# Scan inputs: where the projection is copied and its rows are turned within a half-turn

### What is the reference?

```python
xr, gate = jnp.split(x @ W_in.T, 2, axis=-1)          # 256 channels each
xr = xr + t_emb[:, None, :]
xc = silu(causal_conv4(xr) + b_conv)
xn = layernorm(xc) * ln_g + ln_b
Bm, Cm, dt = jnp.split(xn @ W_xproj.T, 3, axis=-1)    # 16 columns each
dt = jnp.tanh(dt @ W_dt.T + b_dt) * 0.01
Ad = 1.0 + dt * A
Bd = Bm * jnp.minimum(norm(xn), 1.0)
# the scan then takes Ad, Bd, xn, Cm; the gate goes through silu
```

### Which lines change?

The copy of the projection out of PSUM becomes a function of its own (`keep_proj`) and moves ahead of the other pair's silu on ScalarE. On TensorE the step product and the turns of B become `spread_steps` and move from the end of `project` to just behind the next `turn_conv`, ahead of `first`. On VectorE the product that writes bd and the decays (`finish`) moves behind the `normalize` that follows, ahead of that pair's next `convolve`; the clamp of the norm (`square_norm`) stays behind the convolution.

```diff
--- before.py
+++ after.py
@@ -1390,6 +1390,8 @@
                         for h in range(NH):
                             mm = pe.matmul(PS[0:PROJ, X[s], 0:ET], w_proj[:, h, :], xnT[:, h, bass.ds((i * NS + s) * ET, ET)], start=(h == 0), stop=(h == 1))
                         mm.then_inc(proj_raw[s], 1)
+
+                def spread_steps(n, pair):
                     for s in pair:
                         pe.wait_ge(proj_ok[s], n)
                         pe.matmul(PS[0:48, X[s], ET:2 * ET], w_dtT[DT_AT, :], proj[s][DT_AT, :], start=True, stop=True).then_inc(dt_raw[s], 1)
@@ -1406,13 +1408,17 @@
                 project(0, EARLY)
                 with pe.Fori(1, TURNS) as i:
                     turn_conv(i, LATE)
+                    spread_steps(i, EARLY)
                     first(i, EARLY)
                     project(i - 1, LATE)
                     turn_conv(i + 1, EARLY)
+                    spread_steps(i, LATE)
                     first(i, LATE)
                     project(i, EARLY)
                 turn_conv(TURNS, LATE)
+                spread_steps(TURNS, EARLY)
                 project(TURNS - 1, LATE)
+                spread_steps(TURNS, LATE)
 
             @block.scalar
             def _(act):
@@ -1434,16 +1440,21 @@
                         act.wait_ge(xnT_raw[s], n)
                         act.activation(xnT[:, :, bass.ds((i * NS + s) * ET, ET)], PS[:, Y[s], :].rearrange("p (h t) -> p h t", h=NH),
                                        ACT.Copy).then_inc(xnT_ok[s], 1)
+
+                def squares(i, pair):
+                    n = i + 1
                     for s in pair:
                         for b in range(EB):
                             ins = act.activation(sq[s][:, b, :], xn[s][:, b, :], ACT.Square, accum_out=sums[s][:, b:b + 1])
                         ins.then_inc(sq_ok[s], 1)
 
-                def steps(n, pair):
+                def keep_proj(n, pair):
                     for s in pair:
                         act.wait_ge(c_sent[s], 16 * n)
                         act.wait_ge(proj_raw[s], n)
                         act.activation(proj[s][:, :], PS[0:PROJ, X[s], 0:ET], ACT.Copy).then_inc(proj_ok[s], 1)
+
+                def steps(n, pair):
                     for s in pair:
                         act.wait_ge(ad_sent[s], 16 * n)
                         act.wait_ge(dt_raw[s], n)
@@ -1453,18 +1464,26 @@
                 gates(0, LATE)
                 silu(1, EARLY)
                 keep_xn(0, EARLY)
+                squares(0, EARLY)
+                keep_proj(1, EARLY)
                 silu(1, LATE)
                 steps(1, EARLY)
                 with act.Fori(1, TURNS) as i:
                     gates(i, EARLY)
                     keep_xn(i - 1, LATE)
+                    squares(i - 1, LATE)
+                    keep_proj(i, LATE)
                     silu(i + 1, EARLY)
                     steps(i, LATE)
                     gates(i, LATE)
                     keep_xn(i, EARLY)
+                    squares(i, EARLY)
+                    keep_proj(i + 1, EARLY)
                     silu(i + 1, LATE)
                     steps(i + 1, EARLY)
                 keep_xn(TURNS - 1, LATE)
+                squares(TURNS - 1, LATE)
+                keep_proj(TURNS, LATE)
                 steps(TURNS, LATE)
 
             @block.vector
@@ -1513,10 +1532,12 @@
                                                     mv[s][:, b, 0:1], rstd[s][:, b:b + 1], ALU.subtract, ALU.mult)
                         ins.then_inc(xhat_ok[s], 1)
 
-                def finish(n, pair):
+                def square_norm(n, pair):
                     for s in pair:
                         dve.wait_ge(sq_ok[s], n)
                         dve.tensor_scalar(norm2[s][:, :], sums[s][:, :], 1.0, None, ALU.min).then_inc(norm2_ok[s], 1)
+
+                def finish(n, pair):
                     for s in pair:
                         dve.wait_ge(b_raw[s], n)
                         dve.wait_ge(bd_sent[s], 16 * n)
@@ -1530,15 +1551,19 @@
                 convolve(0, EARLY)
                 normalize(1, EARLY)
                 convolve(0, LATE)
-                finish(1, EARLY)
+                square_norm(1, EARLY)
                 with dve.Fori(1, TURNS) as i:
                     normalize(i, LATE)
+                    finish(i, EARLY)
                     convolve(i, EARLY)
+                    square_norm(i, LATE)
+                    normalize(i + 1, EARLY)
                     finish(i, LATE)
-                    normalize(i + 1, EARLY)
                     convolve(i, LATE)
-                    finish(i + 1, EARLY)
+                    square_norm(i + 1, EARLY)
                 normalize(TURNS, LATE)
+                finish(TURNS, EARLY)
+                square_norm(TURNS, LATE)
                 finish(TURNS, LATE)
         signals.clear()
```

### What did one profiled run look like?

The page is one execution under the profiler, slowest core; times in us unless marked ns, Lnnn a source line. Parts: engine busy times, 40 slices in busy tenths (PEclk is TensorE's granted clock), DMA queues, the critical chain, the costliest instruction groups (busy, mean ns, idle before and its releaser), DMA issues. The chain is left out here.

```text
span 1785.8 us, 31470 instructions
## 1 busy us (share of the span) xinstructions
PE 1402.6 (79%) x9608; PEld 1020.6 (57%) x9608; DVE 1258.5 (70%) x3241; ACT 714.6 (40%) x2355; POOL 801.7 (45%) x937
## 2 busy tenths in 40 slices
PE   4786877868667899999956673599999997884995
PEld 3665666656535666666644451355555555663774
DVE  3877877878646788888737774698888985443554
ACT  1443434434346677877733332211121111432442
POOL 0442424423311122222113344699999971474663
PEclk9998999989979999999976776799999998897998
DMA  5000000000099950000000113222222203011334
GB/s 175 1 0 0 0 0 0 0 0 0 11 220 208 205 101 0 0 0 0 0 15 26 29 30 82 59 50 50 50 50 50 50 0 98 25 46 52 93 85 154
DMA packets 113858, 89.88 MB, mean 50 GB/s; under 512 B 15078, under 2 KB 105066, under 8 KB 111490
## 3 DMA queue, kind: packets, MB, share of 16 engines
q1 hardware_dynamic: 109250, 80.61, 20.5%
q0 software_dynamic: 4544, 8.47, 1.5%
HBM read 43.63 MB, written 46.33 MB: 50 GB/s over the span
## 5 line engine op out<-in xcount | busy, mean ns | idle before, releaser
L1750 PE MATMUL PS<-x3T,c_diag 128*64 128x256 f32 x1024 | 249.2, 387 | 0.0
L1831 DVE SCALAR_TENSOR_TENSOR grown<-x3T,decay_now,PS 128x256 f32<-128x256 f32 x512 | 211.9, 476 | 40.7 <-PE PS L1735 29.8
L428 POOL TENSOR_TENSOR scored<-lifted,is_type 128x512 f32<-128x512 f32 x64 | 81.4, 1272 | 300.4 <-ACT lifted L362 300.4
L1750 PEld LDWEIGHTS PS<-x3T,c_diag 128*64 128x64 f32 x1024 | 130.4, 137 | 78.3 <-issue 1.1
L1664 POOL TENSOR_TENSOR bd_diag<-bd_part,same_batch 128x512 fp32r<-128x512 f32 x128 | 157.6, 1264 | 1.3
L939 ACT ACTIVATE weight<-PS,head_nmax 128x128 f32<-128x128 f32 x512 | 144.8, 384 | 17.2 <-DVE head_nmax L1072 17.1
L1735 PE MATMUL PS<-x_part,bd_diag 128*128 128x256 f32 x512 | 95.2, 309 | 36.6 <-POOL bd_diag L1664 35.7
L369 ACT ACTIVATE prob<-logit,neg_max 128x128 f32<-128x128 f32 x128 | 50.0, 393 | 174.7 <-DVE neg_max L482 174.7
L303 PE MATMUL PS<-ident,ac 128*128 128x128 f32 x512 | 72.1, 292 | 58.4 <-ACT v_tok L354 58.4
L1782 ACT ACTIVATE x_part<-x_in 128x2048 fp32r<-128x2048 f32 x16 | 30.6, 1912 | 214.4 <-PE PS L1735 194.6
L1735 PEld LDWEIGHTS PS<-x_part,bd_diag 128*128 128x128 f32 x512 | 69.4, 191 | 80.3 <-issue 56.9
(11 more groups left out here) (340 smaller groups left out, 3631.1 us busy)
## 6 DMA issues: line engine op xcount, KB each, us to landing
rows_d<-no_row SPq DMA_DIRECT2D x7, 3640.0 KB, 43.6
x_in<-xn_d SPq DMA_DIRECT2D x64, 256.0 KB, 4.0
xnT<-rows_d SPq DMA_DIRECT2D x78, 65.0 KB, 1.9
xn_d<-xn SPq DMA_DIRECT2D x16, 256.0 KB, 2.1
gateT<-y_d SPq DMA_DIRECT2D x16, 256.0 KB, 5.6
rows_d<-no_row SPq DMA_DIRECT2D x1, 3705.0 KB, 43.5
xT<-in_xT SPq DMA_DIRECT2D x1, 2048.0 KB, 9.4
mask<-in_mask SPq DMA_DIRECT2D x1, 2048.0 KB, 18.4
```

The costliest lines, as they stand in the source:

```text
L428: pool.tensor_tensor(scored[s][:, :, 0:2, :], lifted[s][:, :, :, :], is_type[s][:, :, 0:2, :], ALU.mult)\
L1750: mm = pe.matmul(PS[0:WIDE, 4 + 2 * k + g // 2, (g % 2) * DI:(g % 2 + 1) * DI], c_diag[k][:, at:at + WIDE], state[j % RING][:, g, :], star ...
L1831: ins = dve.scalar_tensor_tensor(out=grown[:, g, :], in0=state[(j - 1) % RING][:, g, :], scalar=decay_now[k][:, g, tt:tt + 1], in1=PS[:, 2 ...
```

### How fast was the old version?

| | before |
|---|---|
| time, median of 3 runs | 1790.28 us (1787.7 to 1793.22) |
| the profiled execution's own time | 1787.52 us |
| its span in the profile | 1785.8 us |
| TensorE matmul busy | 1402.6 us (79%) |
| VectorE busy | 1258.5 us (70%) |
| ScalarE busy | 714.6 us (40%) |
| GpSimd busy | 801.7 us (45%) |

### What happened to the run time?

The kernel needs nearly the same time, 0.24% less.

| | before | after |
|---|---|---|
| time, median of 17 runs each | 1789.44 us (1785.83 to 1793.22) | 1784.73 us (1782.88 to 1787.84) |
| ratio, with 95% interval | | 0.9976 (0.9967 to 0.9985) |
| span of the profiled execution | 1785.8 us | 1782.4 us |

The kernel became faster by 0.24%, 4.3 us by the ratio, with 2.7 to 5.9 us as the interval. About 9 us were forecast.

What follows compares the result with a forecast made beforehand. It took a cycle of waits to bound the phase, with no engine full: six half-turns about 0.9 us shorter (5.4 us) plus 3.5 us in the last, together about 9 us, giving 1781.5 us, range 1775 to 1788.

Steps and rivals of the forecast that it cites:

- within 0.3%: Whole kernel: time within 0.3% of the kernel before; chance 0.21.
- the one above 0.3%: Whole kernel: faster by over 0.3%; chance 0.72.
- The block between the silu and the turn of the tiles goes: Between convolution's end and statistics: copies, step products and turns of B leave; statistics about 1.1 us after, 3.5 us less.
- The input product waits for bd and loses its overlap with normalize: Behind normalize in each half-turn: normalize 4.6 us, bd 0.3 us, only then the input product; most of 3.5 us given back.
- The input product takes 4.2 to 5.0 us: TensorE's input product, after bd in each half-turn: 4.2 to 5.0 us in the sum.
- the sum: Half-turn terms give 17.1 to 17.9 us, say 17.8 against 18.7; six save 5.4 us, with the last about 9 us.
- its way to the other side: Input product at lower clock (over 5.6 us), copies holding silu back; at 1.5 us more a half-turn, about 1796 us.
- The other half of that way: ScalarE: projection copies, now ahead of the silu, wait for a later projection and hold the silu back.
- The first tap meets GpSimd no more: Start of each convolution: GpSimd has finished scaling, so the first tap takes 1.4 us in place of 3 to 3.6.
- The last stretch: Last half-turn of the phase: no input product there, so the whole 3.5 us stays.

### Why was the prediction right in direction and twice too high?

The main cause of the outcome: the change takes the copy of the projection, with the step products and the turns of B that follow it, out of the chain from one convolution to the next, and the statistics start some 3.5 us earlier; but it writes bd behind normalize. The input product overwrites what bd is read from, so it loses its place beside normalize, starts about 6 us after the convolution's end, and then runs mostly at TensorE's lower clock (0.56 to 0.73 of full speed over the product, 0.65 to 0.87 before). With the copy moved alone the kernel took 1773.48 us against 1786.60 (ratio 0.9936). With bd moved behind normalize as well, it took 1784.45 against 1787.37 (0.9985). With all three parts the ratio is 0.9976. The measured gain of 0.24% lies in the class "within 0.3%", which the prediction gave 0.21, and not in the one above 0.3%, which it gave 0.72.

Point by point:

- *The block between the silu and the turn of the tiles goes.* Right. The statistics started 1.09 us after the convolution's end on average, against 4.58 before; 1.1 was forecast.
- *The input product waits for bd and loses its overlap with normalize.* Right. Normalize took 4.46 us to bd (4.6 forecast) and the product started 0.35 us later (0.3 forecast).
- *The input product takes 4.2 to 5.0 us.* Here the sum failed. From the product's start to the last embedding addition it took 6.08 us on average. The granted clock over the six products was 0.56 to 0.73. The 4.2 to 5.0 us had been read from products of the kernel before that followed other TensorE work without a gap; the one of 5.00 us ran at 0.73, and two of the six there had already taken 5.61 us at 0.65, which the sum left out. In the kernel after, TensorE stood idle some 3.5 us ahead of the turn of the tiles in five of six half-turns, and 1.2 to 1.4 us ahead of the product, which waited for bd. The prediction had this as its way to the other side, at over 5.6 us, but did not put it into its sum. The other half of that way, copies that hold the silu back, came about at the first of the seven convolution ends alone; at the other six the copy was done 2.3 us before the silu. When idle products kept TensorE at work, and the wait for bd stayed, the clock was 1.00, the product took 3.72 us, and the time was 1776.73 us against 1787.37.
- *The first tap meets GpSimd no more.* Right: 1.37 us in place of 2.65 to 3.62 inside the loop, and 13.2 us in place of 23.9 over the phase. The collision went to the multiplies for the decays, 4.7 to 13.2 us, in time that VectorE spends waiting. The Trainium skill, "SBUF — State Buffer", section "Who interferes with whom", says that VectorE's `tensor_scalar` in its two-port modes and GpSimd exclude each other on a shared pair of SBUF ports. By that rule a `tensor_scalar` that comes while GpSimd's scaling holds the ports is held up, and the trace agrees: two multiplies for the decays took 1.80 us beside it and 0.59 us without.
- *The sum.* Six half-turns were to give 5.4 us and gave 0.86: 1.09 to the statistics, 4.46 for normalize, 0.35 for bd, 6.08 for the input product, 0.68 for the last addition, 1.29 for the first tap and 4.75 for the others make 18.70 us, where 17.8 was forecast and 18.68 measured. The last stretch was to keep 3.5 us and kept 2.75. The statistics came 4.18 us earlier there, but some 1.4 us was lost at its end, where TensorE ran slower: its last step products took 1.08 us a set in place of 0.63. So most of the gain came from this one stretch and not, as forecast, from the loop.
- *The change as one piece.* The prediction treated the three parts together. The trace of before already pointed to the part that pays: the projection stood ready before the silu, so with the copy alone moved the step products and the turns of B would lie beside the last taps, bd would be ready when the norm is, and the input product could keep its place. That alone gave 13.1 us by the medians, nearly three times what the whole change gave. Either of the other parts takes most or all of it away: with bd moved as well the ratio was 0.9985, and with the step products and turns of B moved instead it was 1.0021 (1790.08 us against 1786.60), since the statistics then waited for a bd that came 4.45 us after the convolution's end.

What stays open: how the wait for bd and the lower clock add up. Without the wait (B turned into another PSUM bank; 1777.03 us against 1786.60) the half-turn was 17.31 us with the product still at 6.11. Without the lower clock (idle products on TensorE throughout) five of six half-turns were 16.1 us with the wait still there. No run took both away from the change at once.

### What carries over to other kernels?

When work is moved off a chain, look at what the moved piece frees: here bd is the last reader of a PSUM bank, and moving it later moved the next product with it, out of the time that hid it. Cost a matmul group at the clock that it will find, not at the one in the row: if the change leaves TensorE idle ahead of it, the longest row of that group is the safer one to take. Here that was 5.61 us, and the product then took 5.16 to 6.76. And before adding up a change of three parts, add up each part alone.

### What did the runs show of the hardware?

The same 16 matmuls of the input product took 3.62 us with the granted clock at 1.00 and up to 6.76 us in a product whose window shows 0.56. With bd written behind normalize, idle stretches of TensorE of at most 1.8 us, with five and two idle products a half-turn to fill the rest, still went with a clock of 0.54 to 0.71 in the product. Only with nearly none left was it 1.00 in all six. There more work on TensorE made the kernel shorter, by some 7 us against the change (ratios to the kernel before 0.9937 and 0.9976). Idle time in the half-turn as such does not settle it. With the copy moved alone, TensorE stood idle 3.15 to 3.59 us and again 1.50 to 1.96 us ahead of the turns of xn in four half-turns, and the product at the end of the work that followed still had 1.00 each time. In the next half-turn these idle times were 2.82 and 1.95 us, TensorE then worked for 8.9 us on end at 0.50, and the product behind that had 0.65. What decides between these cases was not measured.
